# A third buffer, a later place for a weight's low part and an earlier one for token tiles, in a decoder layer

**Trace summary.** The page is one execution under the profiler, slowest core; times in us unless marked ns, Lnnn a source line. Parts: engine busy times, 40 slices in busy tenths (PEclk is TensorE's granted clock), DMA queues, the critical chain, the costliest instruction groups (busy, mean ns, idle before and its releaser), DMA issues. The chain is left out here.

```text
span 1922.4 us, 28024 instructions
## 1 busy us (share of the span) xinstructions
PE 1794.2 (93%) x10057; PEld 1384.3 (72%) x10057; DVE 1333.6 (69%) x2349; ACT 1027.1 (53%) x1909; POOL 867.3 (45%) x790
## 2 busy tenths in 40 slices
PE   5899988999999999998994899999999999999997
PEld 4688865555555555546662899999899999989996
DVE  7699856566566556644985886777777777767774
ACT  5555544555555555553664323665566656555653
POOL 3378777666666666433230123333333434334332
PEclk9899997999999999999997899999999999999998
DMA  6155674343343343226875623889798978988884
GB/s 219 32 177 172 204 220 101 91 96 74 89 102 81 81 99 89 60 68 207 298 259 211 178 44 104 260 240 277 241 271 259 282 241 264 271 253 249 267 255 81
DMA packets 169866, 339.68 MB, mean 177 GB/s; under 512 B 22432, under 2 KB 75424, under 8 KB 160096
## 3 DMA queue, kind: packets, MB, share of 16 engines
q1 hardware_dynamic: 143424, 280.09, 46.0%
q0 software_dynamic: 25600, 57.70, 13.9%
q10 hardware_dynamic: 704, 0.10, 0.0%
HBM read 240.32 MB, written 95.19 MB: 175 GB/s over the span
## 5 line engine op out<-in xcount | busy, mean ns | idle before, releaser
L884 DVE TENSOR_REDUCE c_mx<-c_unit 128x2 f32<-128x832 f32 x256 | 253.0, 1020 | 211.4 <-PE c_unit L1046 210.9
L968 ACT ACTIVATE c_e<-c_ps 128x512 f32<-128x512 f32 x416 | 244.7, 602 | 244.4 <-PE c_ps L1060 217.3
L1672 DVE TENSOR_TENSOR f_w_low<-f_raw,f_w_high 128x704 fp32r<-128x704 f32 x256 | 220.7, 909 | 58.1 <-ACT f_w_high L1801 58.1
L853 POOL TENSOR_TENSOR c_es<-c_e 128x512 f32<-128x512 f32 x128 | 166.9, 1328 | 167.9 <-ACT c_e L968 167.9
L1639 POOL DMA_INDIRECT out<-f_y,f_row_at x64 | 120.3, 1880 | 255.1 <-DMA out<-f_y,f_row_at 124.4
L115 POOL DMA_INDIRECT ahead_rows<-kv_scratch,ahead_rowidx x208 | 198.2, 953 | 58.6 <-issue 55.5
L1801 ACT CAST f_w_high<-f_raw 128x704 fp32r<-128x704 f32 x256 | 185.3, 782 | 55.9 <-PE f_up L1877 55.6
L1821 ACT ACTIVATE f_silu<-f_up 128x352 f32<-128x352 f32 x128 | 59.2, 463 | 204.7 <-PE f_up L1877 204.7
L1877 PE MATMUL f_up<-f_sup_high,f_xs_high 128*128 128x352 f32 x512 | 130.4, 337 | 21.4 <-DVE f_sup_low L1662 16.2
L1677 DVE TENSOR_TENSOR f_w_low<-f_raw,f_w_high 128x512 fp32r<-128x512 f32 (+1 forms) x192 | 132.1, 708 | 22.2 <-ACT f_w_high L1809 22.2
L1639 POOL DMA_INDIRECT out<-f_z,f_token_at x32 | 51.3, 1605 | 189.6 <-DMA out<-f_y,f_row_at 131.3
(11 more groups left out here) (247 smaller groups left out, 4595.9 us busy)
## 6 DMA issues: line engine op xcount, KB each, us to landing
f_raw<-w SPq DMA_DIRECT2D x64, 1408.0 KB, 6.8
f_raw<-w SPq DMA_DIRECT2D x64, 512.0 KB, 7.4
kv_scratch<-b_kvrow SPq DMA_DIRECT2D x32, 512.0 KB, 3.1
f_raw<-w SPq DMA_DIRECT2D x64, 192.0 KB, 8.8
qh_scratch<-b_qh SPq DMA_DIRECT2D x32, 256.0 KB, 2.7
ql_scratch<-b_ql SPq DMA_DIRECT2D x32, 256.0 KB, 2.3
ahead_q<-qh_scratch SPq DMA_DIRECT2D x32, 256.0 KB, 4.2
c_q<-qh_scratch SPq DMA_DIRECT2D x32, 256.0 KB, 4.4
```

The lines of the kernel that those rows point to most:

```text
L853: nc.gpsimd.tensor_tensor(es[:, u, j], e[:, u, j], e[:, u, 4 + j], ALU.add).then_inc(added, 1)
L884: nc.vector.tensor_reduce(mx[:, h, 2 * m:2 * m + 2, j], unit_of("scores", g, h, p)[:, :, 0:SLOTS], AX_X, ALU.max).then_inc(s1_read, 1)
L968: nc.scalar.activation(e[:, tt % 2, n], ps[at % 2][:], ACT.Exp, scale=SCALE).then_inc(exp_done, 1)
L1672: nc.vector.tensor_tensor(w13[1][:, at], raw13[:, r % 2, k], w13[0][:, at].bitcast(F32), ALU.subtract).then_inc(w13_low, 1)
```

**Starting point.**

- median of three runs: 1920.46 us (1916.32 to 1927.72)
- the profiled execution's own time: 1924.22 us
- its span in the trace: 1922.4 us
- mean granted clock of TensorE: 0.971
- TensorE busy (matmul): 1794.2 us, 93%
- VectorE busy: 1333.6 us, 69%
- ScalarE busy: 1027.1 us, 53%
- GpSimd busy: 867.3 us, 45%
- low parts of the token tiles, line 1624, GpSimd: 32 of 1454 ns
- low parts of the expert weights, line 1672, VectorE: 256 of 909 ns

**Computes.**

```
x = x + attention(layernorm(x))        # x: 4 x 1024 x 512, 16 heads of 32, 8 key heads, rotary
x = x + ffn(layernorm(x))

def attention(h):
    routing = sigmoid(h @ Wr + br)                 # per head and token
    mask = the 409 tokens of each head with the highest routing
    probs = softmax(where(mask, q @ k.T / sqrt(32), -inf))
    return (probs @ v) @ Wo + bo

def ffn(h):
    scores = softmax(h @ gate_w.T)                 # 64 experts
    vals, idx = top_k(scores, 6)                   # at most 128 tokens per expert are kept
    expert(e, t) = (silu(t @ w1[e].T) * (t @ w3[e].T)) @ w2[e].T
    routed = sum over the chosen experts of vals * expert(e, t)
    return routed + (silu(h @ sw1.T) * (h @ sw3.T)) @ sw2.T
```

**Patch.** In the first stage GpSimd makes each low part of the q, k and v weights one block later, behind the normalisation of that block. In the output projection x has three buffers instead of two; half n uses buffer n % 3, and half 2 is loaded at the start. In the feed-forward the token tiles of the shared expert are split (high part on ScalarE, low part on GpSimd) two steps ahead of their use instead of one, and the loads of the tiles behind them are issued one step earlier.

```diff
@@ -202,8 +202,8 @@
             nc.gpsimd.memset(wr[:], 0.0).then_inc(wr_zeroed, 1)
             for n in range(BLOCKS):
                 normalise_last(n)
-                if 3 <= n < 3 + KD:
-                    qkv.take_low(pool, nc.gpsimd, n - 3)
+                if 4 <= n < 4 + KD:
+                    qkv.take_low(pool, nc.gpsimd, n - 4)
 
         @block.vector
         def _(dve):
@@ -1160,7 +1160,7 @@
         att = [half0.att, sb("d_att", [P, KD, HALF])]
         ah = [half0.high, sb("d_ah", [P, KD, HALF], F32R)]
         al = [half0.low, sb("d_al", [P, KD, HALF], F32R)]
-        x = [half0.x, sb("d_x", [P, 4, D])]
+        x = [half0.x, *(sb(f"d_x{s}", [P, 4, D]) for s in (1, 2))]
         wide = sb("d_wide", [P, D])
         left = sb("d_left", [P, 2 * B, 4])
         xrow = sb("d_xrow", [P, 2, 4, D])
@@ -1188,14 +1188,14 @@
         pg, pl, pk = psum("d_pg"), psum("d_pl"), psum("d_pk")
         consts, zeroed = sem("d_consts"), sem("d_zeroed")
         att_in = [half0.att_in, sem("d_att_in")]
-        x_in = [half0.x_in, sem("d_x_in")]
+        x_in = [half0.x_in, *(sem(f"d_x_in{s}") for s in (1, 2))]
         wide_in, biased, offset_set = sem("d_wide_in"), sem("d_biased"), sem("d_offset_set")
         later_high, later_low, projected, added, stat, aggregated = (sem(f"d_{n}") for n in ("later_high", "later_low", "projected", "added", "stat", "aggregated"))
         rooted, inverted, normed, turned, xt_done = (sem(f"d_{n}") for n in ("rooted", "inverted", "normed", "turned", "xt_done"))
         gated, gate_out, lt_turned, ranked, nmax_done = (sem(f"d_{n}") for n in ("gated", "gate_out", "lt_turned", "ranked", "nmax_done"))
         exped, itot_done, masked, row_done, order_done = (sem(f"d_{n}") for n in ("exped", "itot_done", "masked", "row_done", "order_done"))
         order_turned, ordt_done, pad_stored = sem("d_order_turned"), sem("d_ordt_done"), sem("d_pad_stored")
-        x1_stored = [sem(f"d_x1_stored{u}") for u in range(2)]
+        x1_stored = [sem(f"d_x1_stored{s}") for s in range(3)]
         row_stored = [sem(f"d_row_stored{u}") for u in range(2)]
         xt_stored = [sem(f"d_xt_stored{u}") for u in range(2)]
         gates_stored = [sem(f"d_gates_stored{u}") for u in range(2)]
@@ -1221,8 +1221,8 @@
             def load_att(b, u):
                 sp.dma_start(att[u][:], t["att"][b, :, :, u * HALF:(u + 1) * HALF].rearrange("g p s -> p g s")).then_inc(att_in[u], 16)
 
-            def load_x(b, u):
-                sp.dma_start(x[u][:], x_dram[b, u]).then_inc(x_in[u], 16)
+            def load_x(n):
+                sp.dma_start(x[n % 3][:], x_dram[n // 2, n % 2]).then_inc(x_in[n % 3], 16)
 
             def step(b, u, n):
                 tiles = 4 * n
@@ -1245,11 +1245,11 @@
                 if 1 <= n <= HALVES:
                     sp.wait_ge(normed, tiles)
                     sp.dma_start(row_dram[b1, u1][:, :, 0:D], xrow[:, u1]).then_inc(row_stored[u1], 16)
-                    sp.dma_start(x1_dram[b1, u1], x[u1][:]).then_inc(x1_stored[u1], 16)
-                    if n + 1 < HALVES:
-
-                        sp.wait_ge(x1_stored[u1], 16 * (b1 + 1))
-                        load_x(b1 + 1, u1)
+                    sp.dma_start(x1_dram[b1, u1], x[(n - 1) % 3][:]).then_inc(x1_stored[(n - 1) % 3], 16)
+                    if n + 2 < HALVES:
+
+                        sp.wait_ge(x1_stored[(n - 1) % 3], 16 * ((n - 1) // 3 + 1))
+                        load_x(n + 2)
                     sp.wait_ge(xt_done, tiles)
                     sp.dma_start(t["xt2"][b1, u1], xt[:, u1]).then_inc(xt_stored[u1], 16)
                 if n >= 2:
@@ -1263,14 +1263,17 @@
 
             sp.dma_start(wide[:], t["bo"].rearrange("(o n) -> o n", o=1).broadcast_to([P, D])).then_inc(wide_in, 16)
             load_att(0, 1)
-            load_x(0, 1)
+            load_x(1)
+            load_x(2)
             sp.dma_start(gate[:], t["gate"].rearrange("(k p) n -> p k n", p=P)).then_inc(consts, 16)
             sp.dma_start(names[:], t["expert_names"]).then_inc(consts, 16)
             sp.dma_start(left[:], t["left"].rearrange("b u p j -> p (b u) j")).then_inc(consts, 16)
             steps(step)
             sp.wait_ge(pad_stored, 32)
+            for s in range(3):
+                sp.wait_ge(x1_stored[s], 16 * len(range(s, HALVES, 3)))
             for u in range(2):
-                for stored in (x1_stored, row_stored, xt_stored, gates_stored):
+                for stored in (row_stored, xt_stored, gates_stored):
                     sp.wait_ge(stored[u], 16 * B)
                 sp.wait_ge(ord_stored[u], 32 * B)
 
@@ -1287,9 +1290,10 @@
             def add(b, u, n, j):
                 dve.wait_ge(biased, 4 * n + j + 1)
                 dve.wait_ge(projected, 4 * n + j + 1)
-                nc.vector.tensor_tensor(x[u][:, j], po[j % 2][:], x[u][:, j], ALU.add).then_inc(added, 1)
+                rows = x[n % 3][:, j]
+                nc.vector.tensor_tensor(rows, po[j % 2][:], rows, ALU.add).then_inc(added, 1)
                 dve.wait_ge(added, 4 * n + j + 1)
-                nc.vector.bn_stats(stats[:, j], x[u][:, j]).then_inc(stat, 1)
+                nc.vector.bn_stats(stats[:, j], rows).then_inc(stat, 1)
 
             def normalise(n):
                 dve.wait_ge(rooted, n + 1)
@@ -1370,9 +1374,9 @@
             pool.wait_ge(wide_in, 16)
             for n in range(HALVES):
                 b, u = divmod(n, 2)
-                pool.wait_ge(x_in[u], 16 * b + 16)
+                pool.wait_ge(x_in[n % 3], 16 * (n // 3 + 1))
                 for j in range(4):
-                    nc.gpsimd.tensor_tensor(x[u][:, j], x[u][:, j], wide[:], ALU.add).then_inc(biased, 1)
+                    nc.gpsimd.tensor_tensor(x[n % 3][:, j], x[n % 3][:, j], wide[:], ALU.add).then_inc(biased, 1)
 
         @block.scalar
         def _(act):
@@ -1394,7 +1398,7 @@
                     if n not in (1, 2):
                         act.wait_ge(row_stored[u1], 16 * b1)
                     for j in range(4):
-                        nc.scalar.activation(xrow[:, u1, j], x[u1][:, j], ACT.Identity, bias=offset[:, j:j + 1], scale=rs[:, j:j + 1]).then_inc(normed, 1)
+                        nc.scalar.activation(xrow[:, u1, j], x[(n - 1) % 3][:, j], ACT.Identity, bias=offset[:, j:j + 1], scale=rs[:, j:j + 1]).then_inc(normed, 1)
                     if n not in (1, 2):
                         act.wait_ge(xt_stored[u1], 16 * b1)
                     for k in range(KD):
@@ -1602,7 +1606,7 @@
                 sp.wait_ge(sdown_low, 3 * (r + 1))
                 load2(r, t["w2"][r])
             for i in range(STEPS):
-                tile, after, before = tile_begun(i + 1), routed(i + 1), routed(i - 2)
+                tile, after, before = tile_begun(i + 2), routed(i + 1), routed(i - 2)
                 if i == 0:
                     sp.wait_ge(xs_low, 1)
                     load_x(2)
@@ -1639,7 +1643,7 @@
                 nc.gpsimd.indirect_dma_start(t["out"], bass.IndirectOffsetOnAxis(rows[:, what[1]:what[1] + 1], 0), source, None, compute_op=ALU.add).then_inc(scattered, 16)
 
             def step(i):
-                tile, ahead, expert, ended = tile_begun(i + 1), routed(i + 4), routed(i - 3), tile_ended(i - 3)
+                tile, ahead, expert, ended = tile_begun(i + 2), routed(i + 4), routed(i - 3), tile_ended(i - 3)
                 if tile is not None:
                     low_xs(tile)
                 if ahead is not None:
@@ -1835,8 +1839,8 @@
             def step(i):
                 if tile_ended(i - 3) is not None:
                     copy_z(tile_ended(i - 3))
-                if tile_begun(i + 1) is not None:
-                    high_xs(tile_begun(i + 1))
+                if tile_begun(i + 2) is not None:
+                    high_xs(tile_begun(i + 2))
                 if routed(i + 1) is not None:
                     high_xr(routed(i + 1))
                 if routed(i - 2) is not None:
```

**Estimate beforehand.** The prediction asked what stands on TensorE's path in each stage. Gains of 6.5 us (first stage), 1 us (output projection) and 2.5 us (feed-forward) sum to 10 us off 1920.5 us: 1910.5 us, between 1902 and 1919 us.

**Effect.** The kernel now needs 1.0% less time.

| | before | after |
|---|---|---|
| median of four runs | 1919.82 us (1916.32 to 1927.72) | 1900.17 us (1897.99 to 1907.30) |
| the profiled execution's own time | 1924.22 us | 1907.30 us |
| its span in the trace | 1922.4 us | 1905.5 us |

The ratio of the times is 0.9898, with a 95% interval of 0.9858 to 0.9939. The trace after is of the slowest of its four executions, the trace before of one 4.4 us above its median; the two spans differ by 16.9 us.

A forecast was written before the change was run, and what follows sets the result against it.

The forecast's parts named there:

- the three terms: Gains forecast for the first stage (6.5 us), the output projection (1 us) and the feed-forward (2.5 us).
- The third term: Feed-forward: splitting token tiles earlier removes part of TensorE's 5.1 us of waits for their low parts; 2.5 us.
- The low part holds up VectorE's offset, four times: First stage: GpSimd's weight low part delays VectorE's offset; ScalarE idles 2.00 us, four times, 8 us.
- the 8 us counted for four held-up offsets: First stage: 4 x 2.0 us of wait vanishes, less about 1.5 us for collisions or later loads, leaving 6.5 us.
- The third buffer is worth 1 us: Output projection: it frees the bias addition from waiting for loads; VectorE waited 1.2 us for GpSimd, 1 us counted.
- The sum and the range: Whole kernel: 10 us off 1920.5 us gives 1910.5 us, between 1902 and 1919 us.
- The slower way: Feed-forward: GpSimd's earlier low part delays expert weights, up to 32 us, near 1942 us; chance of over 0.5% slower 0.06.

The follow-up runs named there:

- a short execution: Profiled execution of the whole change measured a second time, no further edit, against the kernel before; 1903.44 us against 1916.75 us, ratio 0.9931.
- the long execution: Profiled execution with only the token tiles split two steps ahead, against the kernel before; 1931.43 us against 1930.09 us, ratio 1.0001.

**Why the prediction was right in direction and in the first stage's cause, and too small in the time.**

The forecast was 1910.5 us, 10 us faster, within 1902 to 1919 us; the measured median is 1900.17 us, 19.65 us faster. The step that failed is the price of two of the three terms: the first stage's edit, put at 6.5 us, shortened its stage by 8.6 us, and the third buffer, put at 1 us, shortened the projection by 2.7 us. The third term, 2.5 us for the token tiles, was not there at all. By stages these errors nearly cancel (10.9 us), so they do not account for the whole of the 19.65 us; the remaining 8.7 us stay open.

The main cause of the measured gain is the first stage: with GpSimd's weight low part behind its normalisation, and nothing else changed, the kernel was 10.2 us faster (ratio 0.9947, 0.9920 to 0.9975), and that stage alone shrank from 75.0 us (mean of three traces with the old order, 74.1 to 75.9) to 66.4 us (mean of three with the new one, 66.1 to 66.8).

*The low part holds up VectorE's offset, four times.* Right, and shown. ScalarE's normalisation waits for this offset, a VectorE operation of 128x4. It took 2.25 to 2.28 us when it began while GpSimd's low part of 2.40 us ran, and 0.16 us when it did not. When the old order was kept and the low part only waited for the offset, the stage still fell to 67.8 us in its one trace, 7.2 of the 8.6 us; so it was the held-up offset, and not GpSimd's late normalisation, that cost most of the time. The Trainium skill, page "SBUF — State Buffer", section "Who interferes with whom", says that a VectorE instruction with two SBUF inputs contends with a GpSimd instruction that reads SBUF, and that the order of issue decides which of the two blocks. This trace agrees: the offset, issued 0.15 us after the low part, took 2.28 us in place of 0.16 us for four elements per partition.

*Of the 8 us counted for four held-up offsets, 1.5 us would be given back to collisions with other VectorE work or to later loads.* Wrong: nothing was. Four statistics that ran almost wholly beside a low part took 2.47 us, and four subtractions from PSUM, the first of them beside it, 2.48 us, as they did without it; VectorE's waits for loads of x were 5.3 us against 5.4 us before. The block shrank by 2.07 us, four of them make 8.3 us, and the stage gained 8.6 us. This term, forecast at 6.5 us, was 2 us too small.

*The third buffer is worth 1 us, because VectorE waited 1.2 us for the bias addition.* Wrong in its step from the row to the stage. The row was that of one of the two old buffers; the other, named first_x, had waits of 9.0 us, of which 3.7 us went. The projection shrank from 162.6 us (mean of four, 161.0 to 164.6) to 159.9 us (mean of three, 159.5 to 160.3), 2.7 us. With this edit alone the kernel was 6.4 us faster (1.7 to 10.8 us).

*Splitting the token tiles two steps ahead is worth 2.5 us, half of TensorE's 5.1 us of waits for their low parts.* Wrong: about nothing. With this edit alone the ratio was 1.0001 (0.9978 to 1.0023). TensorE's waits for those low parts did go, 5.1 to 0.5 us, and from the first expert on the stage was 2.3 us shorter (701.9 us against 704.2 us); but the first 20 steps were 2.7 us longer (means of 131.5 us and 128.8 us; the kernel before alone had 131.1 us). ScalarE, asked a step earlier, sat 11.5 to 11.7 us before a tile that had not landed, and TensorE waited 1.8 to 3.3 us for the parts behind it. In all, TensorE waited 3.8 to 4.8 us ahead of the transposes of the shared expert's hidden values in these steps, in the three traces with the edit, and 1.1 to 3.2 us in the four without. I had counted the wait removed and not the wait that asking earlier makes.

*The sum and the range.* By stages the edits give 8.6 + 2.7 - 0.4 = 10.9 us, close to the 10 us of the sum, by luck: the errors cancel. By the kernel's times, each edit alone gave 10.2, 6.4 and -0.2 us, 16.4 us together, each with an interval some 9 to 11 us wide. Measured again, with more executions, the whole change gained 13.2 us (ratio 0.9931, 0.9907 to 0.9956). The first measurement's interval is 11.7 to 27.3 us and the second's 8.4 to 17.8 us, so 10.9 us lies inside the second and just outside the first.

Where the first measurement's 8.7 us beyond 10.9 us come from is open. The range let the rest of the kernel stand still, and it does not: the second stage and the attention, which no edit touches, took 798 to 823 us in seven traces. But in the two traces of the first measurement these stages took 804.7 and 803.8 us, so they are not the source there. Of the 16.9 us between those two spans the first stage has 9.7 us, the projection 2.7 us, the time between it and the feed-forward 1.1 us and the feed-forward 2.7 us; the executions that were not traced show no stages. With the change TensorE's mean granted clock was also a little higher, 0.975 to 0.979 in six executions of the second measurement against 0.970 to 0.975 in the eleven without it; whether that is a cause of the gain or comes of it was not tried. Nor was it settled whether the change makes the attention's long executions rarer: with the whole change two traces show 803.8 and 799.1 us in the untouched stages, and three with old code throughout that stretch and no first-stage edit show 797.9, 804.7 and 822.5 us.

*The slower way*, the earlier tile work holding expert weights back for up to 32 us, did not happen. GpSimd's tile operation took 1.87 us at the median in place of 1.31 us, but VectorE's low parts of the expert weights took 898 ns in place of 909 ns, and among the experts TensorE waited 1.8 us in all with the whole change.

**What to carry to other kernels.**

A tiny VectorE operation between two stages of a ring can be the dearest one: look for operations whose duration is that of a GpSimd instruction rather than of their own size, and put the GpSimd work beside VectorE instructions that a trace shows unharmed. Here those were statistics and a subtraction with one operand in PSUM; a copy with a single SBUF source was held up too (below). Read the waits of all names that a rotating buffer has, and before asking for data a step earlier, see where its load stands in the queue. Where an untouched stage scatters by more than the change is worth, compare stage by stage, not by the total.

**What the runs showed of the hardware.**

VectorE and GpSimd collide in the attention too. VectorE's widening copy of 128x512 took 0.43 us when it met no work of GpSimd, about 0.5 us when it began near the end of a GpSimd addition, 1.00 us when it waited for the rest of one addition of 1.28 us, and 2.25 to 2.28 us in most of the cases when it waited for the next one as well; each of these long ones made TensorE wait some 1.2 us. With 12 and 14 long copies of 32 the stretch took 516 and 522 us, with 1 to 4 it took 499 to 504 us, with the same code there. Of the 23.7 us between the longest and a short execution TensorE's waits for the copies are 12.5 us; its matmuls, busy 484.6 us in place of 473.8 us at a mean granted clock of 0.98 in place of 1.00, are 10.7 us.

The copy has one SBUF source. The same section of the Trainium skill's page "SBUF — State Buffer" says that copies can enter a mode in which they hold the ports shared with GpSimd, and that the order of issue decides who blocks. The traces agree that the copy waits for GpSimd, with 2.27 us in one execution and 1.00 us in another; that it was in such a mode no run shows. In the long execution an addition went ahead of a copy that had begun before it, so the order of issue alone does not explain these lengths. What decides the order was not tried.

TensorE's wait is no measure of what an engine's lateness costs: with the low part held until the offset was done, TensorE waited 6.2 us ahead of three transposes, each of which began 0.1 us after GpSimd's late normalisation had ended, and the stage was only 1.4 us longer than with the low part moved behind it (67.8 us against 66.4 us).
